# The 31 Sinkhorn iterations as straight code in place of a register loop on four engines

## The diff under test

On GpSimd, ScalarE, TensorE and VectorE the hardware loop becomes a loop of the program that writes the kernel. Each engine's instruction stream then holds 31 copies of the body, and `i` is a number: the waits compare with constants, and there is neither a register update nor a branch. Bodies, order and arithmetic are the same.

```diff
@@ GpSimd
-            with g.Fori(0, STEPS) as i:
+            for i in range(STEPS):
                 pool.wait_ge(iz_ready, i * PARTS + 1)
                 g.tensor_tensor(u_now[:], r_sb[:], inv[:, 1, 0, :], ALU.mult).then_inc(u_taken, 1)
                 pool.wait_ge(u_taken, i + 1)
...
@@ ScalarE
-            with act.Fori(0, STEPS) as i:
+            for i in range(STEPS):
                 act.wait_ge(moved_mm, i + 1)
                 act.wait_ge(active_done, i + 1)
                 nc.scalar.activation(moved_each[:], bank[4][:, 0:B], ACT.Copy, accum_out=moved_any[:]).then_inc(any_done, 1)
@@ TensorE
-            with pe.Fori(0, STEPS) as i:
+            for i in range(STEPS):
                 products(i, bank[0], kr, 1, iz_ready, w_mm)
                 pe.wait_ge(moved_ready, i + 1)
                 pe.wait_ge(active_done, i + 1)
...
@@ VectorE
-            with dve.Fori(0, STEPS) as i:
+            for i in range(STEPS):
                 invert(i, 0)
                 dve.wait_ge(any_done, i + 1)
                 v.tensor_scalar(active[:], moved_any[:], 0.5, active[:], ALU.is_gt, ALU.mult).then_inc(active_done, 1)
```

## What the kernel has to compute

```python
def _sinkhorn(M, r, c):
    K = jnp.exp(-M / MU)
    K = K / jnp.maximum(K.sum(axis=(-2, -1), keepdims=True), EPS)
    def step(carry, _):
        u, u_prev, v = carry
        diff = jnp.sqrt(jnp.sum((u - u_prev) ** 2, axis=-1))
        active = jnp.max(diff) > TOL
        v_new = c_ / jnp.maximum(jnp.einsum('bnm,bnk->bmk', K, u), EPS)
        u_new = r_ / jnp.maximum(jnp.einsum('bnm,bmk->bnk', K, v_new), EPS)
        u2 = jnp.where(active, u_new, u)
        v2 = jnp.where(active, v_new, v)
        up2 = jnp.where(active, u, u_prev)
        return ((u2, up2, v2), None)
    (u, _, v), _ = jax.lax.scan(step, (u0, u_prev0, v0), None, length=ITERS + 1)   # 31 steps
    return u * K * jnp.swapaxes(v, -2, -1)
...
x = x + attention(sinkhorn(x, r, c))
x = x + mixture_of_experts(demodulated_projection(x, c))
```

## Where the time went without the edit

| | |
|---|---|
| time before, median of 3 | 231.77 us (231.55 to 231.95) |
| the profiled execution | 232.66 us, its span 230.9 us |
| instructions recorded | 7279 |
| PE, busy | 167.3 us (72%), 2343 matmuls |
| PEld, busy | 132.0 us (57%), 2343 weight loads |
| DVE, busy | 154.7 us (67%), 544 |
| ACT, busy | 103.7 us (45%), 288 |
| POOL, busy | 135.3 us (59%), 292 |
| DMA packets | 20639, 13.93 MB |

### Its profile

One profiled execution on the slowest core, in us unless ns is written; L12 is line 12 of the kernel. 1 busy time (PEld: TensorE's weight loads), 2 busy tenths in 40 slices (PEclk: granted clock), 3 DMA queues, 4 the chain that ended last, 5 costly groups with the idle time before them and its releaser, 6 DMA issues.

```text
span 230.9 us, 7279 instructions
## 1 busy us (share of the span) xinstructions
PE 167.3 (72%) x2343; PEld 132.0 (57%) x2343; DVE 154.7 (67%) x544; ACT 103.7 (45%) x288; POOL 135.3 (59%) x292
## 2 busy tenths in 40 slices
PE   0215666666666666658989999999999799999920
PEld 0114555555555555547556667667667677888720
DVE  0496666666666766674798999999887474655400
ACT  4851000001100000004989999999975520565610
POOL 7253333333333333358948889999994640388883
PEclk9999999999999999999999999999999679999995
DMA  6992279999992000000000000000000105644442
GB/s 179 243 411 77 35 35 30 110 189 183 169 169 25 0 0 0 0 0 3 1 3 0 3 0 0 3 1 3 1 3 12 58 23 136 132 35 42 38 37 24
DMA packets 20639, 13.93 MB, mean 60 GB/s; under 512 B 1552, under 2 KB 20240, under 8 KB 20368
## 3 DMA queue, kind: packets, MB, share of 16 engines
q1 hardware_dynamic: 17168, 11.71, 29.3%
q0 software_dynamic: 2416, 1.52, 5.7%
q10 hardware_dynamic: 1040, 0.52, 0.8%
HBM read 6.98 MB, written 7.75 MB: 64 GB/s over the span
## 4 chain that ended last, share of the span: by engine, by line
PE 45%; issue 27%; POOL 16%; POOLq 4%; DVE 2%; DMA 2%; ACT 2%; SPq 1%; DVEq 0%; ACTq 0%
PE bank L729 11%; PE bank L740 5%; PE bank L834 4%; PE bank L966 3%; POOL u_now L415 3%; PE bank L943 3%; POOL u_diff L419 3%; PE bank L947 3%; POOL u_diff L417 3%; POOL u_prev L424 3%; PE bank L755 2%; DMA modT_sb<-modT_dram 2%; PE bank L920 2%; PE bank L705 2%; POOLq L413 2%
## 5 line engine op out<-in xcount | busy, mean ns | idle before, releaser
L690 PE MATMUL bank<-inv,kr 128*128 128x1 bf16 (+1 forms) x744 | 24.9, 166 | 22.6 <-DVE inv L1023 16.7
L488 POOL TENSOR_TENSOR probsT<-probsT 128x512 f16<-128x512 f32 x32 | 37.1, 1160 | 6.4 <-ACT probsT L310 6.2
L558 ACT ACTIVATE moved_each<-bank 128x8 f32<-128x8 f32 x31 | 5.5, 178 | 76.3 <-PE bank L699 76.3
L690 PEld LDWEIGHTS bank<-inv,kr 128*128 128x128 bf16 x744 | 22.3, 104 | 25.2 <-DVE inv L1023 19.2
L310 ACT ACTIVATE probsT<-bank 128x512 f16<-128x512 f32 x64 | 34.9, 611 | 0.0
L729 PE MATMUL bank<-kT_head,qT_group 128*128 128x512 f32 x64 | 33.6, 610 | 0.7 <-DVE shifted L1069 0.7
L525 POOL DMA_INDIRECT out_dram<-block_out,block_rows x15 | 23.5, 1567 | 14.8 <-ACT block_out L665 11.7
L415 POOL TENSOR_TENSOR u_now<-r_sb,inv 128x8 f32<-128x8 f32 x31 | 7.2, 231 | 41.4 <-DVE inv L1023 39.6
L740 PEld LDWEIGHTS bank<-ident,probs 128*128 128x128 f32 x128 | 15.8, 141 | 16.5 <-issue 10.7
L690 PE MATMUL bank<-inv,kcT 128*128 128x1 bf16 (+1 forms) x744 | 24.3, 166 | 0.0
L1018 DVE TENSOR_TENSOR_SCAN sums<-bank,floor 128x32 f32<-128x32 f32 x62 | 13.9, 224 | 15.2 <-PE bank L690 15.2
(11 more groups left out here) (186 smaller groups left out, 351.2 us busy)
## 6 DMA issues: line engine op xcount, KB each, us to landing
slot_rows_dram<-block_rows SPq DMA_DIRECT2D x8, 520.0 KB, 13.6
gu_sb<-gate_up_dram SPq DMA_DIRECT2D x1, 2304.0 KB, 10.0
down_sb<-down_dram SPq DMA_DIRECT2D x1, 1152.0 KB, 12.3
block_rows<-slot_rows_dram SPq DMA_DIRECT2D x15, 65.0 KB, 2.0
out_dram<-zero_row_dram SPq DMA_DIRECT2D x1, 960.0 KB, 37.9
x_sb<-x_dram SPq DMA_DIRECT2D x2, 256.0 KB, 4.5
xT_sb<-xT_dram ACTq DMA_DIRECT2D x1, 512.0 KB, 4.9
out_dram<-y_sb SPq DMA_DIRECT2D x2, 256.0 KB, 2.7
```

The lines of the kernel that those rows point to most:

```text
L488: g.tensor_tensor(probsT16[:, t % RING, 1], probsT[:, t % RING], probsT16[:, t % RING, 0], ALU.subtract).then_inc(split_done, 1)
L690: last = mm(out[:, COLS * b:COLS * b + PARTS - k], upper(matrix[:, k, b, :]), upper(inv[:, side, 0:PARTS - k, b:b + 1]).rearrange("p k b - ...
```

## Measured

The edit cost 8.7% of the run time.

The changed kernel takes 251.72 us (250.73 to 252.16, 6 runs) against 231.50 us before in the same comparison (6 runs): a ratio of 1.087, 95% interval 1.0845 to 1.0895, so 20.2 us slower. The profiled execution took 251.66 us, its span 249.9 us. Busy times hardly moved (TensorE 164.2 us after 167.3, VectorE 153.5 after 154.7, GpSimd 135.3 in both): what grew is idle time. TensorE's first half step shows it.

What follows compares the result with a forecast made beforehand. A ring between TensorE and VectorE (24 products, scan, reciprocal, twice per 2.79 us iteration) was taken to set the loop's time. 231.8 - 2.0 (GpSimd's earlier chain) + 0.5 (code fetch) = 230.3 us, range 228.3 to 237.0.

Steps and rivals of the forecast that it cites:

- Fetched ahead, this is hidden; I take 0.5 us of loss: TensorE's 30 more body copies must be fetched, about 1 us per 16 KB; fetched ahead this is hidden, likeliest loss 0.5 us.
- The other side named in the prediction: In the loop, fetches queue behind filler-row stores, stopping TensorE some 0.5 us a dozen times: 6 us, 237 us; slower had 0.37.
- The gain of 2 us from a GpSimd chain that ends 0.1 to 0.2 us earlier: Mid-iteration, constant waits let the flag's product slip in before the reciprocal ends, giving back 0.07 us 31 times, about 2 us.
- The back edge of the loop is hidden: At the iteration's end TensorE's branch and register work finish within the reciprocal's wait; the next weight load follows by 0.05 us.

## Review

### Why the prediction was wrong

- **The main cause.** The forecast was 230.3 us and the kernel took 251.7 us, because TensorE stands still once for 16.5 us, waiting for its own code. As a loop its 31 iterations need no code packet at all between 14 and 100 us; written out they need one of 16 KB about every 7 us. The first one wanted while a slow transfer fills 960 KB of output from one DRAM row (36 GB/s, until about 44 us) does not move until that transfer is at its end: the packet moves at 43.4 us, and TensorE, stopped since 29.3 us, goes on at 45.82 us. With TensorE alone written out the kernel took 250.5 us, 18.0 over its loop kernel, the stop being 17.5 us. With everything written out and the same 960 KB filled from SBUF that packet moved at 26.3 us and the stop was gone, at 235.4 us against 232.5 us. With the fill issued behind the other stores the stop moved to 52.8 us and grew to 22.1 us. Of the 19.9 us that the loop grew by, 16.7 are this stop and 3.2 are longer iterations, told below.

- **"Fetched ahead, this is hidden; I take 0.5 us of loss": the step that failed, by 16 us.** It was worked out from how long a code packet takes once it moves: about 1 us for 16 KB. That figure holds: the packet that TensorE waited for took 3.0% of 16 engines' time in a stretch of 2 us, 0.96 us. The wait until it moves was left out, and a packet's share of the engines' time says nothing of it. Code is fetched ahead, but not by enough: with the way free the packet moved 3 us before TensorE came to the place, and behind the slow fill it moved 17 us later than that. The trace before could have warned: from 30 to 45 us the DMA engines moved only 40 GB/s, against 190 GB/s in the 15 us behind, so a slow transfer stood in them when the first new code would be wanted.

- **Crossing from one block of code to the next.** The Trainium skill's page "Runtime: NRT & Kernel Launch", section "Instruction fetch mechanics", says that code streams in blocks of 16 KiB and that "The cost of crossing a 16 KiB boundary is one DMA tail-bump, mostly hidden". The trace agrees with the size (12 packets more, 0.20 MB), and with "mostly hidden" for every block of TensorE's but the one that met the slow fill, which cost 16.5 us. The same section of the Trainium skill says that kernels prefer full unrolling where possible, one reason being that a taken branch to code not at hand forces a fetch. The loop here had no such fetch (no code packet between 14 and 100 us), and the register loop was 20.2 us faster. Once both of the written-out code's costs had been taken away, the two were equally fast within the noise, at a ratio of 1.0021 (0.9989 to 1.0053).

- **The other side named in the prediction.** It said that fetches queue behind the stores of filler rows and stop TensorE a dozen times for 0.5 us, which makes 237 us. The kind of loss was right; the transfer and the size were wrong. The stores of filler rows, 190 GB/s, let code through with one gap of 0.34 us in the run where they came first. It is the fill from a single DRAM row ahead of them that holds it, and it does so in one long stop.

- **The gain of 2 us from a GpSimd chain that ends 0.1 to 0.2 us earlier did not come: a second step that failed.** The thought was that constants in GpSimd's waits bring the flag's small product forward, which then no longer holds TensorE's next weight load 0.07 us back. Neither half held. GpSimd's gap ahead of `moved` was 0.22 us with register waits and 0.22 us with constants; the register updates were not what it consisted of. GpSimd even starts each iteration later, u_now 0.16 us after the reciprocal's end in place of 0.09 us. The flag's product loads its weights 0.26 us after the reciprocal's start, where it was 0.20 us. And once, behind the stop, the flag's product was done early, at 46.15 us with the reciprocal ending at 46.62; the next weight load still began 0.12 us after that end, as it did before the change. With TensorE's code alone written out it was 0.12 us in the same case (47.29 to 47.41 us). So in the written-out code the product is not what holds that load back; for the register loop no run shows it.

- **What the prediction did not see at all: the waits themselves, 3 us.** An instruction that waits for an early and a late event became two once both compared with constants: in the trace the wait for the late one is an instruction of its own, ending after the event, and the real one starts after that. VectorE's reciprocal in the second half step starts 0.33 us after the scan's start in place of 0.26 us. Each iteration grew from 2.79 to 2.87 us in the steady stretch, and to 2.90 us on the mean of the loop without the stop. With VectorE, GpSimd and ScalarE written out and TensorE in its loop the kernel was 3.0 us slower; with the early waits of VectorE and GpSimd moved to instructions ahead of the late event, and the fill from SBUF, the iteration was 2.79 us and the kernel 232.5 us against 231.9 us, no measurable difference. The shares of the two engines were not tried apart.

- **What held.** The back edge of the loop is hidden: TensorE's next weight load followed the reciprocal by 0.05 us with its branch, and with neither branch nor register update, in the straight kernel whose two costs were taken away, no time was won.

- **What stays open.** Why code waits for the whole of the slow fill, and not for one packet of it, is not shown. The Trainium skill's page "DMA: Bandwidth & Descriptors", section "Queues, rings and completion order", under "Arbitration", says that a DMA engine takes turns between its queue rows packet by packet. The traces do not show such turns for code: none moved in the last 20 us of the fill. Nor is it a lack of engine time: with TensorE's code alone written out the DMA engines were 11% busy from 26 to 29 us and 16% from 29 to 32 us, and the packet still did not move before 44.2 us. The record shows when a packet moves and not when it was asked for; that this one was wanted by 26.3 us is taken from the kernel with the fill from SBUF, which ran alike until then. Whether it is the repeated read of one row or the way from DRAM to DRAM that makes the difference was not tried. Of the 3 us of longer iterations, 31 x 0.08 = 2.5 us are the steady lengthening; the rest sits in single longer iterations. They went too when the early waits were moved (30 iterations in 83.9 us, after 87.0 us), but which wait makes them is not shown.

### What to carry to other kernels

Before writing a loop out, ask of each engine when it will need new code, and what lies in the DMA queues at that time: a large transfer at a low rate (here 36 GB/s for over 20 us) is the thing to look for, and a loop that fetches nothing did not feel it. The busy share of the DMA engines is no guide: code was held at 16% busy, and passed among stores from SBUF that kept them full. If long straight code is needed, take the slow transfer away first: the same 960 KB from SBUF removed a stop of 16.5 us. And where an instruction has two waits, give the early one to an instruction ahead of it, so that only the late event holds the one on the critical path.

### What the runs showed of the hardware

- One code packet of 16 KB was held until the end of a slow DRAM-to-DRAM fill in each of the three kernels where TensorE wanted one: stops of 16.5, 17.5 and 22.1 us. At 190 GB/s of stores from SBUF the same code passed.
- TensorE went on 2.3 to 2.5 us after the code packet that it waited for had moved (43.4 to 45.82, 44.2 to 46.49, 27.2 to 29.76, 72.6 to 74.91 us).
- In this program TensorE's code came by the instruction queue q8 in packets of 16 KB, that of the other engines by q14 in packets of 8 KB (6 packets and 0.05 MB in the loop).
- A wait that had become an instruction of its own, its event being the late one, cost 0.07 us on VectorE and as much on GpSimd (u_now starting 0.16 us in place of 0.09 us after the reciprocal's end).
